# An expert layer on one core: weight splits in pairs, one branch a step, input halves one step on

## The chip, the core and the metric

The kernel runs on one core of a Trainium2 chip. The metric is the device time of one execution in microseconds (us); of several executions the median is taken. The core has five engines that work side by side: TensorE (PE, matrix products; PEld are its weight loads), VectorE (DVE), ScalarE (ACT), GpSimd (POOL) and SyncE (SP, which issues most DMAs). Each goes through its own instructions in order and waits on semaphores for the others.

## What is computed

A conditioned two-layer network, then a mixture of experts of which each token takes the best two of eight, and a residual:

```python
h = gelu(x @ fc1_w.T + fc1_b)                      # x: 2 x 1024 x 256, hidden 1024
c = concat([h @ fc2_w.T + fc2_b, h @ experts_w[indices].T + experts_b], -1)
S = sigmoid(c @ Wg);  G, I = top_k(S, 2)           # 2048 tokens, 8 experts
y = gelu(c @ W1[e] + b1[e]) @ W2[e] + b2[e]        # for the tokens of expert e, hidden 1024
out = x + sum over a token's two experts of G * y
```

## The kernel before

Products are made of two-part numbers: every float32 operand is split into a high part (fp32r, written by a copy of ScalarE) and a low part (the operand less its high part, a subtraction of VectorE), and TensorE adds up three products (`SPLITS`, L450).

The first third of the time is the conditioned network and the routing, in 8 units of 256 tokens; it ends near 140 us. Then come the expert units. The rows of one expert are cut in units of 256 rows; the last unit of an expert may have up to 384 ("wide", three tiles of 128). In this data there are 17, called U0 to U16 here. The hidden layer of 1024 has eight chunks of 128; a step is one chunk. In a step:

- TensorE makes the first product of the chunk, f (`unit_first`, L624 to L638, six matmuls, line L634), and, three chunks behind (`BACK`), the second product, s (L640 to L668, line L642). In `expert_unit` (L676) the order is f3, turn_x, s0, f4, s1, ... f7, s4, and then the next unit's f0, s5, f1, s6, f2, s7. So s0 to s7 here name the second products of one unit, and the next unit's f0 stands behind s4. turn_x (L475) transposes the next unit's input rows into `xps`. f0 waits for `xlo_done`, the low half of the turned input, and f of chunk c for the gelu of chunk c - 2 (`gelu_done` at C * v + c - 1), whose bank it takes.
- ScalarE (`expert_hidden`, L865) makes gelu g from the product (L774), the high part of it, hi_h (L780), and, where the unit says so, one chunk of the high part of the next expert's W1 (`closed`, the last unit of an expert) and of W2 (`opened`, the first unit), `split_hi`, L853 to L863. In steps 4 and 5 it copies the two halves of the next unit's turned input (`more`, L883; `hi_x_part`, L755). In step 6 it fetches the next unit's description from memory.
- VectorE (`expert_lows`, L1196 on) makes the low part of the chunk, lo_h (L925), the unit before's result (`expert_y`, steps 2 to 4), the capture of the next unit's gates (L1137, step 4), the low halves of the turned input (`lo_x_part`, L1176, steps 5 and 6; the first waits until both high halves are done) and the low parts of the weights (`split_lo`, L1186 and L1192).

Both engines run a conditional branch for W1 and one for W2 in each step, whether or not there is something to split. SyncE loads a unit's rows when the capture of the unit before is done (`load_unit`), and an expert's raw weights when the splits that last used their buffer are done (`load_raw`). GpSimd adds results into the output by indirect DMA.

What the units split: W1 and W2 in U0, U3, U4, U15; W2 alone in U1, U5, U9; W1 alone in U2, U8, U14; nothing in U6, U7, U10 to U13 and U16. Wide are U2, U3, U14, U15 and U16. U0 and U4 give TensorE one tile of second product instead of two.

Of the kernel before, what the change touches and what calls it, by code (L numbers as in the profile page):

```python
# [18 lines left out]
P = 128  # L19
# [5 lines left out]
ACT = mybir.ActivationFunctionType  # L25
# [10 lines left out]
def adaln_ffn(nc, x, itok, fc1_w, fc1_b, fc2_w, fc2_b, exp_w, exp_b, wg, w1, b1, w2, b2, out):  # L36
# [20 lines left out]
    PIECES = 4  # L57
# [14 lines left out]
    with ExitStack() as ctx:  # L72
# [294 lines left out]
        def _(pool):  # L367
# [25 lines left out]
            def split_first(m):  # L393
# [3 lines left out]
                for n in range(PIECES):  # L397
                    part = slice(n * KD * F // PIECES, (n + 1) * KD * F // PIECES)
                    nc.gpsimd.tensor_scalar(hi[:, part], wraw[m][:, 0, part], 1.0, 0.0, ALU.mult, ALU.add
                                            ).then_inc(w_hi[m], C // PIECES)  # L400
                for n in range(PIECES):
                    part = slice(n * KD * F // PIECES, (n + 1) * KD * F // PIECES)
                    hold(w_hi[m], (n + 1) * (C // PIECES))
                    done = nc.gpsimd.tensor_tensor(lo[:, part], wraw[m][:, 0, part], hi[:, part].bitcast(F32),
                                                   ALU.subtract)
# [337 lines left out]
        def _(act):  # L743
# [109 lines left out]
            def split_hi(m, e, c):  # L853

                slot = bass.ds(e % 2, 1)
                act.wait_ge(raw_landed[m], e * 16 + 16)
                if m == 0:
                    dst, src = w1s[:, 0, :, c * P:(c + 1) * P], wraw[0][:, slot, :].rearrange(
                        "p o (k f) -> p (o k) f", k=KD)[:, :, c * P:(c + 1) * P]  # L860
                else:
                    dst, src = w2s[:, slot, 0, c, :], wraw[1][:, slot, c * D:(c + 1) * D]
                nc.scalar.activation(dst, src, ACT.Copy).then_inc(w_hi[m], 1)  # L863

            def expert_hidden(i, e, opened, closed, n_rows):  # L865
                v = NV + i
                for c in range(C):
                    gelu(v, c, ACT.Gelu_apprx_tanh, biasT[:, bass.ds(e * C + (C + c), 1)], n_rows)
                    hi_h(v, c, n_rows)
                    if c in (4, 5):  # L870
                        more(i, c - 4)
                    if c == 6:
                        units_of.fetch(i + 1)
                    with act.If(closed > 0):
                        split_hi(0, e + 1, c)
                    with act.Else():
# [27 lines left out]
        def _(dve):  # L904
# [275 lines left out]
            def split_lo(m, e, c):  # L1180
                slot = bass.ds(e % 2, 1)
                dve.wait_ge(w_hi[m], C * e + (c + 1))
                if m == 0:
                    hi, lo = (w1s[:, h, :, c * P:(c + 1) * P] for h in range(2))
                    raw = wraw[0][:, slot, :].rearrange("p o (k f) -> p (o k) f", k=KD)[:, :, c * P:(c + 1) * P]
                    done = nc.vector.tensor_tensor(lo, raw, hi.bitcast(F32), ALU.subtract)  # L1186
                    if c in (C // 2 - 1, C - 1):
                        done.then_inc(w_ready[0], 1)
                else:
                    hi, lo = (w2s[:, slot, h, c, :] for h in range(2))  # L1190
                    raw = wraw[1][:, slot, c * D:(c + 1) * D]
                    done = nc.vector.tensor_tensor(lo, raw, hi.bitcast(F32), ALU.subtract)  # L1192
                    if c == C - 1:
                        done.then_inc(w_ready[1], 1)

            def expert_lows(i, e, opened, closed, n_rows, before=None):  # L1196

                for c in range(C):
# [5 lines left out]
                    if c == 4:  # L1204
# [11 lines left out]
                    with dve.If(closed > 0):  # L1216
                        split_lo(0, e + 1, c)
                    with dve.Else():
                        dve.nop()
                    with dve.If(opened > 0):  # L1220
                        split_lo(1, e + 1, c)
                    with dve.Else():
                        dve.nop()
# [51 lines left out]
```

## Time and profile before

| | us |
|---|---|
| median of 3 runs (436.64 to 438.47) | 436.71 |
| the profiled execution, own time | 435.04 |
| its span | 433.2 |
| PE busy | 370.2 (85%) |
| DVE busy | 236.9 (55%) |
| ACT busy | 256.3 (59%) |
| POOL busy | 116.8 (27%) |

The span is what the trace covers, from the first to the last instruction; the execution's own time has 1.8 us around it. Busy time is an average over stages that have different limits, so what a stage can gain is read from its waits. The groups of costliest instructions of the page are the two products of the experts (L634: 139.4 us, L642: 130.2 us).

### The profile page before, as it was taken

The numbers are of one execution on the slowest core, as the hardware profiler recorded it, in microseconds if no ns is written. First come the engines' busy times: TensorE is split into PE (matmuls) and PEld (weight loads), VectorE is DVE, ScalarE is ACT, GpSimd is POOL, SyncE is SP. The second block draws the span as 40 slices with busy tenths as digits, with TensorE's granted clock in tenths as the row PEclk, the third lists the DMA queues.
The fourth block names the chain that finished last, engine by engine and source line by source line (L and its number), as shares of the span: only waits on it lengthen the run. The fifth ranks groups of instructions, "written<-read, shape, count | busy, mean of one in ns | idle before, by whom it ended". The sixth has DMA issues, their size and how long they took to land.

```text
span 433.2 us, 12454 instructions
## 1 busy us (share of the span) xinstructions
PE 370.2 (85%) x2995; PEld 360.0 (83%) x2996; DVE 236.9 (55%) x686; ACT 256.3 (59%) x580; POOL 116.8 (27%) x108
## 2 busy tenths in 40 slices
PE   7899899999977476899985889898899999999960
PEld 6799899999876475899985888897789989999950
DVE  4454865565664425666767644466545444666530
ACT  4645566666410537777887756576765556787610
POOL 2241633333352000303214032211421122204061
PEclk9999999999998958999998989999999999999995
DMA  7963052211125853616574643317531233213042
GB/s 219 392 259 119 26 173 74 75 50 44 47 98 167 229 197 106 186 19 155 149 211 82 196 72 62 55 36 218 82 59 37 27 62 62 47 15 36 0 49 25
DMA packets 33354, 45.67 MB, mean 105 GB/s; under 512 B 2762, under 2 KB 29714, under 8 KB 33170
## 3 DMA queue, kind: packets, MB, share of 16 engines
q1 hardware_dynamic: 25072, 35.28, 25.8%
q0 software_dynamic: 7584, 9.85, 14.3%
q10 hardware_dynamic: 674, 0.24, 0.5%
q8 instruction: 12, 0.20, 0.2%
q14 instruction: 12, 0.10, 0.1%
HBM read 31.87 MB, written 15.59 MB: 110 GB/s over the span
## 4 chain that ended last, share of the span: by engine, by line
PE 57%; issue 13%; DVE 8%; ACT 7%; ACTq 3%; DVEq 3%; DMA 3%; SPq 1%; POOL 1%; POOLq 0%
PE hps L634 18%; PE yps L642 14%; PE yps L471 11%; PE hps L460 9%; ACT g L774 5%; PE xps L480 3%; ACT hT L780 2%; DMA cbias<-in_L_cond_experts_b 2%; DVE hT L925 2%; PE rL L526 1%; DVE xT L1176 1%; DVEq L1192 1%; DMA out_rows<-ysb,yidx 1%; ACTq L235 1%; POOL out_rows L443 1%
## 5 line engine op out<-in xcount | busy, mean ns | idle before, releaser
L634 PE MATMUL hps<-xT,w1s 128*128 (+1 forms) x816 | 139.4, 307 | 34.0 <-ACT g L774 12.4
L925 DVE TENSOR_TENSOR hT<-g,hT 128x256 fp32r<-128x256 f32 (+1 forms) x200 | 91.7, 462 | 112.4 <-ACT hT L780 110.5
L634 PEld LDWEIGHTS hps<-xT,w1s 128*128 128x128 f32 x816 | 118.7, 195 | 39.9 <-issue 37.3
L774 ACT ACTIVATE g<-hps,biasT 128x256 f32<-128x256 f32 (+1 forms) x200 | 99.2, 496 | 77.5 <-PE hps L634 37.8
L642 PE MATMUL yps<-w2s,hT 128*128 (+1 forms) x888 | 130.2, 286 | 1.7 <-DVE rows L1140 1.0
L428 POOL DMA_INDIRECT out_rows<-ysb,yidx x39 | 62.0, 1589 | 221.3 <-DVE yidx L1170 214.3
L642 PEld LDWEIGHTS yps<-w2s,hT 128*128 128x128 f32 x888 | 118.5, 193 | 2.5 <-issue 1.5
L780 ACT ACTIVATE hT<-g 128x256 fp32r<-128x256 f32 (+1 forms) x200 | 87.7, 439 | 27.5 <-PE yps L471 23.2
L471 PE MATMUL yps<-fc2T,hT 128*128 (+1 forms) x384 | 56.8, 289 | 1.4 <-DVE rows L948 1.3
L460 PE MATMUL hps<-xT,fc1T 128*128 128x256 f32 x384 | 55.1, 282 | 0.4 <-ACT g L774 0.4
L471 PEld LDWEIGHTS yps<-fc2T,hT 128*128 128x128 f32 x384 | 49.9, 188 | 2.0 <-issue 2.0
L460 PEld LDWEIGHTS hps<-xT,fc1T 128*128 128x128 f32 x384 | 49.3, 188 | 0.7 <-ACT g L774 0.6
L415 POOL DMA_INDIRECT expert_rows<-rows,idx x32 | 31.7, 990 | 51.7 <-DVE fillpos L990 44.1
L1192 DVE TENSOR_TENSOR w2s<-raw,w2s (+1 forms) x56 | 23.8, 425 | 22.6 <-issue 17.1
L863 ACT ACTIVATE w2s<-raw x56 | 23.4, 418 | 11.4 <-issue 7.6
L1186 DVE TENSOR_TENSOR w1s<-raw,w1s 128x256 fp32r<-128x256 f32 x56 | 23.9, 427 | 10.2 <-issue 6.2
L863 ACT ACTIVATE w1s<-raw 128x256 fp32r x56 | 23.0, 411 | 4.2 <-issue 4.0
L585 PE MATMUL yps<-ones 128*128 128x128 bf16 x136 | 16.8, 236 | 4.3 <-issue 3.1
L480 PE MATMUL xps<-ident,xu 128*128 128x128 f32 x134 | 20.2, 287 | 0.0
L1176 DVE TENSOR_TENSOR xT<-xps,xT 128x384 f32 (+1 forms) x32 | 17.8, 556 | 1.9 <-issue 1.6
L1140 DVE TENSOR_TENSOR rows<-yps,b2bc 128x256 f32<-128x256 f32 (+1 forms) x32 | 15.3, 483 | 4.4 <-PE yps L642 2.6
L480 PEld LDWEIGHTS xps<-ident,xu 128*128 128x128 f32 x134 | 16.7, 150 | 0.2
(133 smaller groups left out, 215.3 us busy)
## 6 DMA issues: line engine op xcount, KB each, us to landing
raw<-in_L_ffn_W SPq DMA_DIRECT2D x16, 1024.0 KB, 6.9
xu<-expert_rows SPq DMA_DIRECT2D x17, 397.5 KB, 3.3
expert_rows<-fill SPq DMA_DIRECT2D x8, 397.5 KB, 5.3
xu<-in_x SPq DMA_DIRECT2D x8, 256.0 KB, 2.8
raw<-in_L_cond_fc_w SPq DMA_DIRECT2D x3, 512.0 KB, 5.8
b2bc<-in_L_ffn_b SPq DMA_DIRECT2D x1, 1024.0 KB, 11.9
out_rows<-ysb,yidx POOLq DMA_INDIRECT x39
raw<-in_L_cond_fc_w SPq DMA_DIRECT2D x2, 256.0 KB, 7.3
```

The source lines that it names most:

```text
L415: pool.indirect_dma_start(xs[:, :], bass.IndirectOffsetOnAxis(ap=idx[q][:, k, j:j + 1], axis=0), xrow[q][:, j, :], None).then_inc(scattere ...
L428: pool.indirect_dma_start(out[:, :], bass.IndirectOffsetOnAxis(ap=yidx[:, j:j + 1], axis=0), ysb[:, j, :], None, compute_op=ALU.add).then_ ...
L460: mm = nc.tensor.matmul(hps[:, c % 2, 0:n_rows], w[:, a, k, c * P:(c + 1) * P], cols(b, k), start=(n == 0), stop=(n == 3 * KD - 1))
L471: mm = nc.tensor.matmul(yps[:, j, 0:width], hT[:, a, c, j * P:(j + 1) * P], w(b, c), start=(c == 0 and n == 0), stop=(c == C - 1 and n == 2))
L480: mm = nc.tensor.transpose(xps[:, k, j * P:(j + 1) * P], xu[:, j, k * P:(k + 1) * P], ident[:, :])
L634: mm = nc.tensor.matmul(hps[:, c % 2, 0:n_rows], w1s[:, a, k, c * P:(c + 1) * P], xT[:, bass.ds(v % 2, 1), b, k, 0:n_rows], start=(n == 0) ...
L642: mm = nc.tensor.matmul(yps[:, j, 0:D], hT[:, a, c, j * P:(j + 1) * P], w2s[:, bass.ds(slot, 1), b, c, :], start=(c == 0 and n == 0), stop ...
L774: nc.scalar.activation(g[:, c, 0:n_rows], hps[:, c % 2, 0:n_rows], func, bias=bias).then_inc(gelu_done, 1)
L780: nc.scalar.activation(hT[:, 0, c, 0:n_rows], g[:, c, 0:n_rows], ACT.Copy).then_inc(hhi_done, 1)
L863: nc.scalar.activation(dst, src, ACT.Copy).then_inc(w_hi[m], 1)
L925: nc.vector.tensor_tensor(hT[:, 1, c, 0:n_rows], g[:, c, 0:n_rows], hT[:, 0, c, 0:n_rows].bitcast(F32), ALU.subtract).then_inc(hsplit_done, 1)
L1192: done = nc.vector.tensor_tensor(lo, raw, hi.bitcast(F32), ALU.subtract)
```

## The change

Four edits, all in the expert units.

- Weights are split in pairs of chunks: 128x512 elements in one instruction in place of two of 128x256, W1 in odd steps (pair n in step 2n + 1), W2 in even steps. So each step has one branch on ScalarE and one on VectorE, where there were two. The semaphores `w_hi` count pairs.
- ScalarE's gelu no longer waits for the low part of the same chunk of the unit before (`hsplit_done`), nor its high part for that unit's second product (`s2_done`).
- The copies of the next unit's input halves move from ScalarE's steps 4 and 5 to 3 and 4, VectorE's low halves from 5 and 6 to 4 and 5, the capture from 4 to 3.
- GpSimd's first split counts the same pieces (still four), one each.

```diff
-    PIECES = 4
+    PIECES = C // 2
...
-            def split_hi(m, e, c):
+            def split_hi(m, e, n):
-                slot = bass.ds(e % 2, 1)
+                slot, at = bass.ds(e % 2, 1), slice(2 * n * P, (2 * n + 2) * P)
                 act.wait_ge(raw_landed[m], e * 16 + 16)
                 if m == 0:
-                    dst, src = w1s[:, 0, :, c * P:(c + 1) * P], wraw[0][:, slot, :].rearrange(
-                        "p o (k f) -> p (o k) f", k=KD)[:, :, c * P:(c + 1) * P]
+                    dst, src = w1s[:, 0, :, at], wraw[0][:, slot, :].rearrange("p o (k f) -> p (o k) f", k=KD)[:, :, at]
                 else:
-                    dst, src = w2s[:, slot, 0, c, :], wraw[1][:, slot, c * D:(c + 1) * D]
+                    dst = w2s[:, slot, 0, 2 * n:2 * n + 2, :].rearrange("p o c d -> p (o c d)")
+                    src = wraw[1][:, slot, 2 * n * D:(2 * n + 2) * D].rearrange("p o r -> p (o r)")
                 nc.scalar.activation(dst, src, ACT.Copy).then_inc(w_hi[m], 1)
...
                 for c in range(C):
-                    gelu(v, c, ACT.Gelu_apprx_tanh, biasT[:, bass.ds(e * C + (C + c), 1)], n_rows)
-                    hi_h(v, c, n_rows)
-                    if c in (4, 5):
-                        more(i, c - 4)
+                    act.wait_ge(s1_done, C * v + c + 1)
+                    nc.scalar.activation(g[:, c, 0:n_rows], hps[:, c % 2, 0:n_rows], ACT.Gelu_apprx_tanh,
+                                         bias=biasT[:, bass.ds(e * C + (C + c), 1)]).then_inc(gelu_done, 1)
+                    act.wait_ge(gelu_done, C * v + c + 1)
+                    nc.scalar.activation(hT[:, 0, c, 0:n_rows], g[:, c, 0:n_rows], ACT.Copy).then_inc(hhi_done, 1)
+                    if c in (3, 4):
+                        more(i, c - 3)
                     if c == 6:
                         units_of.fetch(i + 1)
-                    with act.If(closed > 0):
-                        split_hi(0, e + 1, c)
-                    with act.Else():
-                        act.nop()
-                    with act.If(opened > 0):
-                        split_hi(1, e + 1, c)
-                    with act.Else():
-                        act.nop()
+                    if c % 2:
+                        with act.If(closed > 0):
+                            split_hi(0, e + 1, c // 2)
+                        with act.Else():
+                            act.nop()
+                    else:
+                        with act.If(opened > 0):
+                            split_hi(1, e + 1, c // 2)
+                        with act.Else():
+                            act.nop()
...
-            def split_lo(m, e, c):
-                dve.wait_ge(w_hi[m], C * e + (c + 1))
+            def split_lo(m, e, n):
+                dve.wait_ge(w_hi[m], PIECES * e + (n + 1))
...
-                    if c == 4:
+                    if c == 3:
                         with dve.If(units - i > 1):
                             capture(i + 1)
...
-                    if c in (5, 6):
+                    if c in (4, 5):
                         with dve.If(units - i > 1):
-                            lo_x_part(NV + i + 1, (NV + i + 1) % 2, c - 5)
+                            lo_x_part(NV + i + 1, (NV + i + 1) % 2, c - 4)
```

VectorE's `split_lo` and its branches take the pairs in the same way as `split_hi`. On ScalarE, in the body for units of two tiles, this stands in step 4 before: gelu, the high part, then the first input half (L759) behind its own branch.

```order
L772 REGISTER_ALU
L221 REGISTER_ALU [waits s1_done]
L774 ISA [waits hsplit_done]
L774 ACTIVATE g<-hps,biasT 128x256
L780 ACTIVATE hT<-g 128x256 [waits s2_done,gelu_done]
L884 REGISTER_ALU
L884 COMPARE_AND_BRANCH
L757 REGISTER_ALU
L759 ISA [waits s1_done,tr_done]
L759 ACTIVATE xT<-xps 128x384
```

Now, in step 3 of the same body, and with the one branch of that step (W1) behind it:

```order
L870 REGISTER_ALU
L871 ISA [waits s1_done]
L871 ACTIVATE g<-hps,biasT 128x256
L874 ACTIVATE hT<-g 128x256 [waits gelu_done]
L891 REGISTER_ALU
L891 COMPARE_AND_BRANCH
L757 REGISTER_ALU
L759 ISA [waits s1_done,tr_done]
L759 ACTIVATE xT<-xps 128x384
...
L880 COMPARE_AND_BRANCH
...
L863 ACTIVATE w1s<-raw 128x2x256
```

The input half stands one step earlier, one waiting instruction ahead of gelu is gone, and the split behind it is a pair. On VectorE, same body, the second low half of the turned input (L1176) stood behind lo_h of step 6:

```order
L1192 TENSOR_TENSOR w2s<-raw,w2s 128x256
L1220 UNCONDITIONAL_BRANCH
L1222 UNCONDITIONAL_BRANCH
L924 REGISTER_ALU
L925 TENSOR_TENSOR hT<-g,hT 128x256 [waits hhi_done]
L1210 COMPARE_AND_BRANCH
L1176 ISA x2
L1176 TENSOR_TENSOR xT<-xps,xT 128x384
```

Now both halves (L1183) stand in steps 4 and 5, with the W2 pair of step 4 between them:

```order
L1177 COPY yidx<-meta 128x3
L1217 COMPARE_AND_BRANCH
...
L1183 TENSOR_TENSOR xT<-xps,xT 128x384
...
L1199 TENSOR_TENSOR w2s<-raw,w2s 128x512
...
L932 TENSOR_TENSOR hT<-g,hT 128x256 [waits hhi_done]
L1217 COMPARE_AND_BRANCH
L1183 ISA x2
L1183 TENSOR_TENSOR xT<-xps,xT 128x384
```

The second half is behind lo_h of step 5 in place of step 6. Counted over the whole program, ScalarE has 364 rows in place of 484 and VectorE 648 in place of 808; TensorE's order is the same.

## Rows read from the trace of the kernel before

**Rows 1.** TensorE's waits from 140 us on: who, for whom; total us, times, longest.

```profile
PE hps L634 <- ACT g L774: 12.4, 14, 3.7
PE hps L634 <- DVE xT L1176: 10.5, 7, 2.7
```

**Rows 2.** Order of time, TensorE, plain hand-overs: start us, us, instruction, idle before.

```profile
266.35 0.98 PE L634 MATMUL hps<-xT,w1s 128*128 x6 [0.87 <-ACT g L774]
...
277.40 0.87 PE L634 MATMUL hps<-xT,w1s 128*128 x6
278.11 0.85 PE L642 MATMUL yps<-w2s,hT 128*128 x6
279.85 0.98 PE L634 MATMUL hps<-xT,w1s 128*128 x6 [0.88 <-ACT g L774]
...
363.33 1.31 PE L634 MATMUL hps<-xT,w1s 128*128 x6 [0.86 <-ACT g L774]
```

**Rows 3.** Order of time, VectorE, U7: lo_h of chunks 5 and 6, second half.

```profile
276.94 0.43 DVE L925 TENSOR_TENSOR hT<-g,hT 128x256 fp32r<-128x256 f32 x1 [0.62 <-ACT hT L780]
...
278.43 0.42 DVE L925 TENSOR_TENSOR hT<-g,hT 128x256 fp32r<-128x256 f32 x1 [0.28 <-ACT hT L780]
278.81 0.56 DVE L1176 TENSOR_TENSOR xT<-xps,xT 128x384 f32 x1
```

**Rows 4.** Order of time, ScalarE, U7: hi_h of chunk 3, gelu 4, first half.

```profile
272.75 0.42 ACT L780 ACTIVATE hT<-g 128x256 fp32r<-128x256 f32 x1
274.28 0.47 ACT L774 ACTIVATE g<-hps,biasT 128x256 f32<-128x256 f32 x1 [1.11 <-PE hps L634]
...
275.24 0.49 ACT L759 ACTIVATE xT<-xps 128x384 f32 x1
```

**Rows 5.** Order of time, TensorE: f0 behind U0, U3, U4, U8, U9, U15.

```profile
166.83 1.11 PE L634 MATMUL hps<-xT,w1s 128*128 x6 [2.71 <-DVE xT L1176]
...
217.67 0.98 PE L634 MATMUL hps<-xT,w1s 128*128 x6 [0.48 <-DVE xT L1176]
...
235.70 1.60 PE L634 MATMUL hps<-xT,w1s 128*128 x6 [3.67 <-ACT g L774]
...
293.96 0.98 PE L634 MATMUL hps<-xT,w1s 128*128 x6 [1.52 <-DVE xT L1176]
...
309.22 0.98 PE L634 MATMUL hps<-xT,w1s 128*128 x6 [1.78 <-DVE xT L1176]
...
397.98 1.30 PE L634 MATMUL hps<-xT,w1s 128*128 x6 [0.43 <-DVE xT L1176]
```

**Rows 6.** Groups by shape, ScalarE and VectorE: busy us, mean ns, idle before.

```profile
L863 ACT ACTIVATE w1s<-raw 128x256 fp32r x56 | 23.0, 411 | 4.2 <-issue 4.0
L759 ACT ACTIVATE xT<-xps 128x384 f32 x32 | 15.5, 483 | 0.4
L805 ACT ACTIVATE fc2T<-yps 128x512 fp32r<-128x512 f32 x6 | 3.6, 598 | 4.6 <-PE yps L499 4.6
...
L1186 DVE TENSOR_TENSOR w1s<-raw,w1s 128x256 fp32r<-128x256 f32 x56 | 23.9, 427 | 10.2 <-issue 6.2 <-ACT w1s L863 2.7
...
L1018 DVE TENSOR_TENSOR fc2T<-yps,fc2T 128x512 fp32r<-128x512 f32 x6 | 4.1, 682 | 0.0
```

**Rows 7.** Order of time, ScalarE: gelus 2 and 3 of U4, gelu 6 of U8.

```profile
224.24 0.48 ACT L774 ACTIVATE g<-hps,biasT 128x256 f32<-128x256 f32 x1
...
226.03 0.47 ACT L774 ACTIVATE g<-hps,biasT 128x256 f32<-128x256 f32 x1
...
291.61 0.47 ACT L774 ACTIVATE g<-hps,biasT 128x256 f32<-128x256 f32 x1 [0.18 <-issue]
```

**Rows 8.** Busy time by stretch: length, each engine's busy us, PEclk, DMA share, GB/s.

```profile
235.70:240.00 4.30, 4.30 (x23) 4.30 (x24) 2.43 (x6) 2.68 (x8) 0.99 (x1) 0.60 0.67 71
...
251.80:256.40 4.60, 4.58 (x25) 4.58 (x26) 1.62 (x5) 2.84 (x7) 1.55 (x1) 0.63 0.52 58
...
296.00:364.00 68.00, 61.15 (x500) 58.85 (x499) 33.79 (x89) 43.30 (x98) 17.28 (x11) 1.00 0.38 80
```

**Rows 9.** Order of time, TensorE: f3 of U1, behind the one-tile unit U0.

```profile
173.29 0.97 PE L634 MATMUL hps<-xT,w1s 128*128 x6 [1.44 <-issue]
```

More of the change, by code:

```diff
@@ L399, in split_first @@
                     nc.gpsimd.tensor_scalar(hi[:, part], wraw[m][:, 0, part], 1.0, 0.0, ALU.mult, ALU.add
-                                            ).then_inc(w_hi[m], C // PIECES)
+                                            ).then_inc(w_hi[m], 1)
                 for n in range(PIECES):
                     part = slice(n * KD * F // PIECES, (n + 1) * KD * F // PIECES)
-                    hold(w_hi[m], (n + 1) * (C // PIECES))
+                    hold(w_hi[m], n + 1)
                     done = nc.gpsimd.tensor_tensor(lo[:, part], wraw[m][:, 0, part], hi[:, part].bitcast(F32),
@@ L1178, in lo_x_part @@
                     done.then_inc(xlo_done, 1)
-            def split_lo(m, e, c):
-                slot = bass.ds(e % 2, 1)
-                dve.wait_ge(w_hi[m], C * e + (c + 1))
+            def split_lo(m, e, n):
+                slot, at = bass.ds(e % 2, 1), slice(2 * n * P, (2 * n + 2) * P)
+                dve.wait_ge(w_hi[m], PIECES * e + (n + 1))
                 if m == 0:
-                    hi, lo = (w1s[:, h, :, c * P:(c + 1) * P] for h in range(2))
-                    raw = wraw[0][:, slot, :].rearrange("p o (k f) -> p (o k) f", k=KD)[:, :, c * P:(c + 1) * P]
+                    hi, lo = (w1s[:, h, :, at] for h in range(2))
+                    raw = wraw[0][:, slot, :].rearrange("p o (k f) -> p (o k) f", k=KD)[:, :, at]
                     done = nc.vector.tensor_tensor(lo, raw, hi.bitcast(F32), ALU.subtract)
-                    if c in (C // 2 - 1, C - 1):
+                    if n % 2:
                         done.then_inc(w_ready[0], 1)
                 else:
-                    hi, lo = (w2s[:, slot, h, c, :] for h in range(2))
-                    raw = wraw[1][:, slot, c * D:(c + 1) * D]
+                    hi, lo = (w2s[:, slot, h, 2 * n:2 * n + 2, :].rearrange("p o c d -> p (o c d)") for h in range(2))
+                    raw = wraw[1][:, slot, 2 * n * D:(2 * n + 2) * D].rearrange("p o r -> p (o r)")
                     done = nc.vector.tensor_tensor(lo, raw, hi.bitcast(F32), ALU.subtract)
-                    if c == C - 1:
+                    if n == PIECES - 1:
                         done.then_inc(w_ready[1], 1)
@@ L1215, in expert_lows @@
                         units_of.fetch(i + 1)
[L1216 to L1223, printed above, removed]
+                    if c % 2:
+                        with dve.If(closed > 0):
+                            split_lo(0, e + 1, c // 2)
+                        with dve.Else():
+                            dve.nop()
+                    else:
+                        with dve.If(opened > 0):
+                            split_lo(1, e + 1, c // 2)
+                        with dve.Else():
+                            dve.nop()
             def expert_unit(i, e, this, before=None):
```

## The prediction

> **What bounds the kernel now.** I read the waits of TensorE first, over the expert stretch (140 us to the end) [rows 1]. TensorE is the busiest engine, and nearly all that it waits there, 22.9 us in 21 waits, stands ahead of a first product (f) and is put down to ScalarE's gelu (12.4) or to VectorE's xT (10.5). The second view is the order of time on TensorE around one hand-over from unit to unit [rows 2]: f7 starts at 277.40, s4 0.71 us later at 278.11, and the next unit's f0 should follow after another 0.71, at 278.82. It starts at 279.85. The view names gelu as releaser, but in the code f0 waits for the gelu of chunk 6, not 7, and for xlo_done, VectorE's second half of the turned input. That half ends at 278.81 + 0.56 = 279.37 [rows 3], and f0 follows 0.48 later; in five of the six hand-overs of [rows 5] the view itself says xT. So I take every hand-over wait as one for the input halves: six of 0.84 to 0.88 us in units that split nothing (U6, U7, U10 to U13; first and last in [rows 2]), and those of the splitting units in [rows 5]: 2.71 (U0 to U1), three of 1.78 to 1.80 behind U1, U5 and U9 (the last stands there), 3.67 behind U4, 1.52 behind U8, and 0.48 and 0.43 behind the wide units U3 and U15. The wide units otherwise keep TensorE full.
>
> **Halves one step earlier, plain units.** Take U7. ScalarE's idle time ahead of g4 (274.28) is 1.11 us, and hi_h of chunk 3 starts at 272.75 and takes 0.42 [rows 4, 6]. The transposes follow f3 on TensorE, f4 stands behind them, and so g4 could not run earlier anyway: the first half (0.48 [rows 6]) fits into that idle time, and its wait for tr_done holds up nothing that could have run. The second half then stands where the first stood, 275.24. VectorE's low halves come after chunks 4 and 5: lo_h of chunk 5 is at 276.94, a half follows its lo_h by 0.38 (278.43 to 278.81) and takes 0.56, so the input is split at 277.88, and with the same 0.48 TensorE could start at 278.36. It is ready at 278.82. The wait goes, with 0.46 us to spare, and f0 gains 279.85 - 278.82 = 1.03 us, of which 0.11 is the longer first group after a wait (0.98 against 0.87 [rows 2]). Next in line is gelu 7 (before f1): it needs no more than it has now. **6 x 1.03 = 6.2 us.** The capture moves with it, 0.18 us on VectorE, and waits for rows that the transposes have already used; SP's next load of rows, which waits for the capture, starts a step earlier.
>
> **Wide units.** 0.48 + 0.43 + 2 x 0.11 = **1.1 us**; their low halves move by a whole step of about 2 us.
>
> **Pairs.** Two splits of 128x256 cost ScalarE 2 x 0.41 = 0.82, one of 128x512 I put at 0.60 from the 128x512 copies out of PSUM [rows 6]: 0.22 saved a pair. No row shows such a copy out of SBUF, so the ends are 0.82 (nothing saved) and 0.41. On VectorE 2 x 0.43 becomes 0.68 by the same kind of row, ends 0.86 and 0.43. A branch that is not taken shows 0.18 us ahead of g where ScalarE is the bound [rows 7]; half of them go. In the plain units these savings lie beside TensorE's work and are worth nothing.
>
> U8 (W1 only): from chunk 4 to the next unit's g0 ScalarE goes from one instruction to the next ([rows 7] has the gelu of chunk 6 there), so after the input wait is gone f1 and f2 wait for gelu. ScalarE sheds two pairs and two untaken branches there, 0.44 + 0.36, and 0.3 in the first step of U9: **1.1 us**, less than the 1.52 of the wait.
>
> U1, U5, U9 (W2 only): the low half now comes after lo_h of chunk 5, but a W2 pair of VectorE (0.68) stands between the two halves. ScalarE's chunk 5 ends about when that pair does; lo_h 0.42, the half 0.56 and the 0.48 behind it leave about 0.6 us of the 1.78 as a wait. **3 x 1.3 = 3.9 us** with the restart.
>
> U0 and U4 (both splits): ScalarE is the bound all through; a step takes 226.03 - 224.24 = 1.79 [rows 7], a pair of steps 3.58. Afterwards it is two gelus (0.47), two copies (0.42), two pairs (0.60) and some 0.1 of branches: 3.1 to 3.2, so 4 x 0.42 = 1.7 us less a unit. The input wait (2.71, 3.67) is then mostly replaced by waits for gelu 7 and the next g0. To U4 comes 0.5 that ScalarE gains in U3 and TensorE cannot use there. And the clock: after the 3.67 us TensorE ran 4.30 us at 0.60 of its speed, mostly at 1.2 GHz, the lower of its two levels, and after the 1.80 behind U5 4.60 us at 0.63 [rows 8]. At full speed these stretches are 1.7 us shorter each. With the waits cut to about 1.1 and 0.6 I take 1.4 of each, and 0.4 behind U0, where gelu bounds the stretch anyway. U0: 1.7 + 0.4, U4: 1.7 + 0.5 + 1.4, together **5.7 us**; U5's clock **1.4 us**.
>
> The Trainium skill ("TensorE: Matmul & The Clock Gate", part 1) has the clock set by how busy the array has lately been, which is why shorter waits should keep it up. The trace agrees at U4 and U5, but the equal wait behind U9 lies in a stretch granted 1.00 throughout [rows 8]. If no clock comes back, the sum loses 1.4 + 1.4 + 0.4 = 3.2 us and gives 420.5.
>
> **The dropped waits** save ScalarE a sequencer instruction ahead of each gelu. They were long satisfied (a unit old), and I price them at nothing; the bound above is 0.1 us in the last unit's chain. The first product of a chunk is behind the second product that read the old one, so no new order arises.
>
> **Sum.** 6.2 + 1.1 + 1.1 + 3.9 + 5.7 + 1.4 = 19.4 us. The profiled execution took 435.04 (a span of 433.2 and 1.8 around it), the median of the runs is 436.71, 0.4% above it; I subtract from the median: **417.3 us**. What stays: the code gaps on TensorE, of which the 1.44 at U1's f3 is one [rows 9], the routing half, and the tail after the last product.
>
> **Rivals.**
> *ScalarE and VectorE keep the splitting units.* If a pair costs twice a chunk (no saving) and the low half still comes late behind the W2 pair, U0, U4 and U8 lose their 1.7, 1.7 and 0.4, the W2 units about half of 3.9, and the clock stays low: 19.4 - 3.8 - 2 - 3.2 = 10.4, 426. Half of that is 422. For it: VectorE lags ScalarE in U4 and the two engines hand over at each pair. Against: the 128x512 rows. Chance 0.18.
> *The view's releaser is right:* the six plain waits end with gelu 7. Then only ScalarE's lighter steps 5 to 7 move f0, by about 0.4 each, and the sum is 6 x 0.6 = 3.6 less: 421. Against: the count in the code, and the xT rows of [rows 5]. Chance 0.07.
> *More goes:* all 22.9 us of [rows 1], the slow stretches (3.4) and the restarts (14 x 0.11): 27.8, 409. ScalarE's load in U0 and U4 speaks against it. Chance 0.09.
> *Slower, by code loading.* ScalarE's and VectorE's loops now lie differently, and the branch targets with them. TensorE shows what a jump can cost: 1.44 us of "issue" when the loop comes back to the two-tile body after a one-tile unit [rows 9]. One such gap a unit on the engine that is the bound would add 17 x 1.44 = 24.5 us to 417.3: 442. It decides from 19.4 / 1.44, some 14 of 17 units. Against: both loop bodies get shorter (ScalarE's program goes from 484 to 364 rows, VectorE's from 808 to 648), and no gap of that size stands on ScalarE within the loop today. Chance 0.04. The Trainium skill ("Runtime: NRT & Kernel Launch", Instruction fetch mechanics) says that a taken branch to code outside the loaded pages stalls for a fetch; by that rule fewer and shorter branches should rather help.
> *No change:* the halves are early, but another wait of the same length stands behind them (gelu 7 ahead of f1 in every unit). For the plain units the 0.46 to spare speaks against it. Chance 0.04, 436.
>
> **How the numbers follow.** The forecast, 412 to 421, has 0.58. The range for 8 in 10 reaches into the first three rivals: 411 to 425; about 0.05 lies below it, 0.06 above in the first two, and 0.08 in the last two. A measurement can tell about 0.5% (2.2 us) from no change: faster 0.92, within 0.04, slower 0.04.
>
> **What would show it.** In the new trace, the plain hand-overs without a wait ahead of f0 and a unit period of about 12.4 us instead of 13.5; W2 units with some 0.6 us of wait; 128x512 splits near 0.60 (ScalarE) and 0.68 (VectorE); steps of about 1.6 us in U4 instead of 1.79; the granted clock at 1.00 behind U4 and U5. I am wrong if the plain waits remain, if gelu takes their place, or if gaps of "issue" appear on ScalarE or VectorE inside the loop.

## The result, and the profile after

The changed kernel takes **410.06 us** (median of 4 runs, 408.89 to 412.24), the kernel before on the same chip 437.59 (4 runs, 436.64 to 439.95): ratio 0.937, 95% interval 0.931 to 0.943. The gain is 27.5 us where 19.4 were predicted, and the time lies 0.9 us below the predicted range.

The page of the profiled execution, first its busy times, then the two products of the experts:

```profile
span 410.5 us, 11422 instructions
PE 365.1 (89%) x2995; PEld 358.2 (87%) x2996; DVE 227.1 (55%) x630; ACT 244.2 (59%) x524; POOL 119.6 (29%) x108
...
L634 PE MATMUL hps<-xT,w1s 128*128 (+1 forms) x816 | 135.3, 301 | 16.4 <-issue 8.3
L642 PE MATMUL yps<-w2s,hT 128*128 (+1 forms) x888 | 127.6, 282 | 0.5 <-DVE hT L932 0.5
```

ScalarE has 56 instructions less (28 pairs of W1 and 28 of W2 in place of twice as many), and TensorE's idle time ahead of first products has fallen to 16.4 us. The waits of TensorE over the expert stretch (who for whom; total us, times, longest), against [rows 1]:

```profile
PE hps L634 <- issue: 8.3, 5, 5.1
PE hps L634 <- ACT g L871: 5.1, 6, 1.4
...
PE hps L634 <- DVE xT L1183: 2.3, 3, 1.2
```

Of 22.9 us for gelu and xT, 7.4 are left. A hand-over of unsplit units, U11 to U12, in order of time on TensorE (start, length, instruction, idle time ahead): f7, s4, f0, and later s7 and f3 of U12:

```profile
315.63 0.85 PE L634 MATMUL hps<-xT,w1s 128*128 x6
316.31 0.87 PE L642 MATMUL yps<-w2s,hT 128*128 x6
317.02 0.87 PE L634 MATMUL hps<-xT,w1s 128*128 x6
...
320.52 0.85 PE L642 MATMUL yps<-w2s,hT 128*128 x6
321.29 0.98 PE L634 MATMUL hps<-xT,w1s 128*128 x6
```

f0 follows s4 by 0.71 us, with no wait, where [rows 2] has 0.84 to 0.88. And f3 follows s7 by 0.77, where 1.05 stood before (326.53 to 327.58, at U11's start): a second gap that the prediction didn't speak of. VectorE ahead of that f0 (lo_h of chunk 5, then the second input half), to set beside [rows 3]:

```profile
314.83 0.43 DVE L932 TENSOR_TENSOR hT<-g,hT 128x256 fp32r<-128x256 f32 x1
315.23 0.56 DVE L1183 TENSOR_TENSOR xT<-xps,xT 128x384 f32 x1
```

The input is split at 315.79, and f0 starts 1.23 later. The half has 0.75 us to spare over the 0.48 of a hand-over.

What still waits on TensorE in the splitting units: f0, f1, f2 and f3 of U1, f0 and f3 of U5, f0 of U6 (beside [rows 5] and [rows 9]; f7 of U4 with 0.28 and f2 of U5 with 0.63 are not shown):

```profile
167.08 0.98 PE L634 MATMUL hps<-xT,w1s 128*128 x6 [0.52 <-DVE xT L1183]
...
168.83 1.02 PE L634 MATMUL hps<-xT,w1s 128*128 x6 [0.42 <-ACT g L871]
...
171.11 0.97 PE L634 MATMUL hps<-xT,w1s 128*128 x6 [0.90 <-ACT g L871]
...
173.88 0.97 PE L634 MATMUL hps<-xT,w1s 128*128 x6 [1.44 <-ACT g L871]
...
228.89 0.99 PE L634 MATMUL hps<-xT,w1s 128*128 x6 [1.17 <-DVE xT L1183]
...
234.80 0.97 PE L634 MATMUL hps<-xT,w1s 128*128 x6 [1.44 <-ACT g L871]
...
243.34 0.99 PE L634 MATMUL hps<-xT,w1s 128*128 x6 [0.61 <-DVE xT L1183]
```

The granted clock behind U4's and U5's hand-overs (length, busy us of PE, PEld, DVE, ACT, POOL, PEclk, DMA share, GB/s), where [rows 8] has 0.60 and 0.63:

```profile
228.90:233.00 4.10, 3.47 (x26) 3.26 (x27) 2.60 (x6) 3.41 (x8) 3.49 (x3) 1.00 0.58 64
...
243.30:248.00 4.70, 4.48 (x36) 4.29 (x36) 2.14 (x5) 2.96 (x8) 3.00 (x2) 1.00 0.71 78
```

The first of these two does not repeat in every execution. Two runs below, e4_halves_pairs and e4_again, are of one and the same kernel. Behind U4 their f0 waits 1.18 and 1.17 us, and the stretch that follows has the granted clock at 0.58 in the one, mostly the lower level (1.2 GHz), and at 1.00 (2.4 GHz) in the other:

```profile
227.30:231.40 4.10, 4.10 (x21) 4.10 (x22) 2.60 (x6) 3.33 (x8) 3.49 (x3) 0.58 0.59 64
```

```profile
230.41:234.51 4.10, 3.48 (x26) 3.26 (x27) 2.60 (x6) 3.33 (x8) 3.49 (x3) 1.00 0.58 64
```

U5, into which that stretch reaches, takes 13.81 us in the first and 13.27 in the second.

And the wider splits, grouped by shape (count, busy us, mean ns, idle ahead), ScalarE and VectorE:

```profile
L863 ACT ACTIVATE w1s<-raw 128x512 fp32r x28 | 17.5, 626 | 0.3 <-issue 0.2
...
L1193 DVE TENSOR_TENSOR w1s<-raw,w1s 128x512 fp32r<-128x512 f32 x28 | 19.3, 691 | 6.7 <-ACT w1s L863 3.9 <-issue 1.8
```

0.63 and 0.69 us where 0.60 and 0.68 were taken.

Where the 22.7 us between the spans (433.2, 410.5) lie: unit by unit, from one gelu 0 to the next, against the sum of the prediction. (The stretch ahead of U0 took 3.7 us longer in this profiled execution. U0's gelu 0 starts between 143.8 and 147.5 us in the profiles of this study, in no order of their edits there.)

| | predicted | measured |
|---|---|---|
| U6, U7, U10 to U13 (unsplit) | 6.2 | 8.2 |
| U8 (W1 only) | 1.1 | 2.3 |
| U1, U5, U9 (W2 only), with the clock behind U5 | 5.3 | 8.0 |
| U0, U4 (both), with the clock behind U4 | 5.7 | 6.1 |
| U2, U3, U14 to U16 and the tail | 1.1 | 1.9 |
| sum | 19.4 | 26.4 |

(Some 0.8 of the clock behind U4 shows in U5, since U4's slow stretch reached past U5's gelu 0.) Every group gave more, U0 and U4 only a little. Each column comes from one profiled execution, and U1 is the row to distrust: in a second profile of the same kernel (after_again) it takes 14.67 us instead of 13.06, with the granted clock at 0.57 behind its f3 (173.55 to 177.55) where 1.00 stood here. With it the W2 group would have 6.4 instead of 8.0. The unsplit units repeat to 0.04 us, and their 2.0 us above the forecast need a cause that no wait of the list names.

### The profile page after: what moved, and what is told of

Same layout as the page of the kernel before. It is cut to its first block, busy times and chain, and to the rows that moved or that the text cites. A ratio compares the mean times of both kernels' runs of the same rounds, so it can differ in the third digit from the quotient of the medians.

```text
span 410.5 us, 11422 instructions
## 1 busy us (share of the span) xinstructions
PE 365.1 (89%) x2995; PEld 358.2 (87%) x2996; DVE 227.1 (55%) x630; ACT 244.2 (59%) x524; POOL 119.6 (29%) x108
## 4 chain that ended last, share of the span: by engine, by line
PE 71%; DMA 8%; issue 6%; DVE 5%; SPq 2%; POOL 2%; ACT 2%; DVEq 1%; POOLq 1%; ACTq 1%
PE hps L634 22%; PE yps L642 20%; PE hps L460 11%; PE yps L471 11%; PE xps L480 3%; DMA out_rows<-ysb,yidx 3%; DMA raw<-in_L_cond_fc_w 2%; DMA raw<-in_L_ffn_W 2%; DMA expert_rows<-fill 1%; PE yps L499 1%; PE rL L526 1%; ACT g L871 1%; POOL out_rows L443 1%; POOL out_rows L428 1%; SPq L323 1%
## 5 line engine op out<-in xcount | busy, mean ns | idle before, releaser
L634 PE MATMUL hps<-xT,w1s 128*128 (+1 forms) x816 | 135.3, 301 | 16.4 <-issue 8.3
L634 PEld LDWEIGHTS hps<-xT,w1s 128*128 128x128 f32 x816 | 115.4, 190 | 20.6 <-issue 18.5
L871 ACT ACTIVATE g<-hps,biasT 128x256 f32<-128x256 f32 (+1 forms) x136 | 68.4, 503 | 60.8 <-PE hps L634 58.2
L874 ACT ACTIVATE hT<-g 128x256 fp32r<-128x256 f32 (+1 forms) x136 | 61.1, 450 | 4.3
L460 PE MATMUL hps<-xT,fc1T 128*128 128x256 f32 x384 | 58.5, 294 | 0.0
L460 PEld LDWEIGHTS hps<-xT,fc1T 128*128 128x128 f32 x384 | 52.8, 201 | 0.0
L780 ACT ACTIVATE hT<-g 128x256 fp32r<-128x256 f32 x64 | 26.6, 417 | 23.5 <-PE yps L471 23.5
L774 ACT ACTIVATE g<-hps,biasT 128x256 f32<-128x256 f32 x64 | 30.2, 473 | 13.0 <-PE hps L460 12.5
L1199 DVE TENSOR_TENSOR w2s<-raw,w2s (+1 forms) x28 | 19.4, 694 | 11.0 <-ACT w2s L863 8.9
L1193 DVE TENSOR_TENSOR w1s<-raw,w1s 128x512 fp32r<-128x512 f32 x28 | 19.3, 691 | 6.7 <-ACT w1s L863 3.9
L863 ACT ACTIVATE w2s<-raw x28 | 17.7, 632 | 5.3 <-issue 3.9
L1183 DVE TENSOR_TENSOR xT<-xps,xT 128x384 f32 (+1 forms) x32 | 17.8, 555 | 1.5 <-issue 0.9
```

Of the source, the lines that this page charges most:

```text
L460: mm = nc.tensor.matmul(hps[:, c % 2, 0:n_rows], w[:, a, k, c * P:(c + 1) * P], cols(b, k), start=(n == 0), stop=(n == 3 * KD - 1))
L634: mm = nc.tensor.matmul(hps[:, c % 2, 0:n_rows], w1s[:, a, k, c * P:(c + 1) * P], xT[:, bass.ds(v % 2, 1), b, k, 0:n_rows], start=(n == 0) ...
L774: nc.scalar.activation(g[:, c, 0:n_rows], hps[:, c % 2, 0:n_rows], func, bias=bias).then_inc(gelu_done, 1)
L780: nc.scalar.activation(hT[:, 0, c, 0:n_rows], g[:, c, 0:n_rows], ACT.Copy).then_inc(hhi_done, 1)
L871: nc.scalar.activation(g[:, c, 0:n_rows], hps[:, c % 2, 0:n_rows], ACT.Gelu_apprx_tanh, bias=biasT[:, bass.ds(e * C + (C + c), 1)]).then_i ...
L874: nc.scalar.activation(hT[:, 0, c, 0:n_rows], g[:, c, 0:n_rows], ACT.Copy).then_inc(hhi_done, 1)
```

## The experiments

**The parts alone.** First the input halves and the capture, moved in the kernel before (on VectorE the capture from step 4 to 3, the low halves from 5 and 6 to 4 and 5):

```diff
-                    if c in (4, 5):
-                        more(i, c - 4)
+                    if c in (3, 4):
+                        more(i, c - 3)
...
-                    if c == 4:
+                    if c == 3:
                         with dve.If(units - i > 1):
                             capture(i + 1)
...
-                            lo_x_part(NV + i + 1, (NV + i + 1) % 2, c - 5)
+                            lo_x_part(NV + i + 1, (NV + i + 1) % 2, c - 4)
```

> The kernel before with only the input halves and the capture moved one step; chunks, branches and waits as before. Theory (the hand-over wait is the gain): the six plain hand-overs lose their wait (0.84 to 0.88 us) as in the full change, together some 8 us, the wide ones 1, and the splitting units part of theirs: 11 to 15 us less than before, over half of the full change's 27. Rival (lighter ScalarE is the gain: fewer instructions and branches): at most 6 us less, and waits for xT or gelu of the old size remain ahead of f0.

Measured: 428.79 us beside 437.62, ratio 0.983 (0.977 to 0.988): 8.8 us, less than the theory's and more than the rival's. An unsplit unit (U11) fell from 13.50 to 12.61 us, by 0.89, about the 0.87 of the wait, and the view shows what came next. ScalarE's gelus 6 and 7 of U11 and gelu 0 of U12, then TensorE's s7 and f3:

```profile
330.99 0.47 ACT L774 ACTIVATE g<-hps,biasT 128x256 f32<-128x256 f32 x1 [0.37 <-PE hps L634]
332.78 0.47 ACT L774 ACTIVATE g<-hps,biasT 128x256 f32<-128x256 f32 x1 [0.87 <-DVE hT L925]
334.65 0.48 ACT L774 ACTIVATE g<-hps,biasT 128x256 f32<-128x256 f32 x1 [0.94 <-DVE hT L925]
```

```profile
336.19 0.87 PE L642 MATMUL yps<-w2s,hT 128*128 x6
337.52 0.74 PE L634 MATMUL hps<-xT,w1s 128*128 x4 [0.46 <-issue]
```

TensorE now waits 0.46 at f3, the top of its loop. And ScalarE "waits" 0.9 us ahead of gelu 7 and gelu 0 for a low part of VectorE that was made a whole unit, 12 us, earlier. That part cannot be what ScalarE waits for. The trace also keeps the records of ScalarE's sequencer, the part of an engine that takes its instructions in order, waits and branches. They fill the stretch: behind the high part of chunk 7, at 333.29, come the step's two branches, the branches and register reads of the loop turn and the two waits, up to 334.59, and gelu 0 starts at 334.65.

Then the pairs and the single branch, on ScalarE and on VectorE, with the halves and the waits as before:

```diff
-                    with act.If(closed > 0):
-                        split_hi(0, e + 1, c)
...
-                    with act.If(opened > 0):
-                        split_hi(1, e + 1, c)
...
+                    if c % 2:
+                        with act.If(closed > 0):
+                            split_hi(0, e + 1, c // 2)
...
+                    else:
+                        with act.If(opened > 0):
+                            split_hi(1, e + 1, c // 2)
...
```

> The kernel before with only the pairs and the one branch a step; input halves in the old steps, waits kept. Theory: plain hand-overs keep a wait of about 0.8 us; U0 and U4, where ScalarE is the bound, gain about 2 each, the other splitting units some 0.5 each: 4 to 9 us less than before. Rival (lighter ScalarE is the gain): 15 us or more less.

Measured: 425.55 us, ratio 0.972 (0.968 to 0.977), 12.1 us: between the theory's number and the rival's. An unsplit unit gains 0.24 even with the input halves in their old place (13.26 us).

Then the dropped waits alone (gelu waits for s1_done and hsplit_done, hi_h for gelu_done and s2_done), and the change without this edit:

```diff
-                    gelu(v, c, ACT.Gelu_apprx_tanh, biasT[:, bass.ds(e * C + (C + c), 1)], n_rows)
-                    hi_h(v, c, n_rows)
+                    act.wait_ge(s1_done, C * v + c + 1)
+                    nc.scalar.activation(g[:, c, 0:n_rows], hps[:, c % 2, 0:n_rows], ACT.Gelu_apprx_tanh,
+                                         bias=biasT[:, bass.ds(e * C + (C + c), 1)]).then_inc(gelu_done, 1)
+                    act.wait_ge(gelu_done, C * v + c + 1)
+                    nc.scalar.activation(hT[:, 0, c, 0:n_rows], g[:, c, 0:n_rows], ACT.Copy).then_inc(hhi_done, 1)
```

> The kernel before with only ScalarE's two implied waits dropped. Theory: satisfied waits cost a sequencer instruction that lies beside other work: 0 to 1 us less, within the noise. Rival (the waits sat on ScalarE's path at each gelu): 0.05 us or more at each of 136 gelus, 5 us or more less.

> The changed kernel with the two waits put back: halves moved, pairs, one branch. Theory: within 1 us of the changed kernel, 26 to 28 us less than before. Rival (the dropped waits pay once the rest is gone): 3 us or more slower than the changed kernel.

Measured: 435.01 us alone, ratio 0.995 (0.992 to 0.998), 2.6 us, between the two forecasts; and 413.21, ratio 0.946 (0.942 to 0.950), for the change without them, 3.1 above the 410.06 of the kernel after, which was timed apart. Both point to waits that are long satisfied and still not free; the runs further down put a number on it. Three parts alone make 23.5 us; the whole makes 27.5, so they help each other.

**Instruction size or branch?** Two instructions of 128x256 under the one branch of a step, for W1 and W2, on ScalarE and VectorE:

```diff
-                            split_hi(0, e + 1, c // 2)
+                            split_hi(0, e + 1, c - 1)
+                            split_hi(0, e + 1, c)
...
-                            split_hi(1, e + 1, c // 2)
+                            split_hi(1, e + 1, c)
+                            split_hi(1, e + 1, c + 1)
...
```

> The kernel after, but each pair of chunks is split by two instructions of 128x256 under the one branch of the step, on ScalarE and on VectorE; so the branches are halved and the instructions are not. Theory (the branches, and not the size of the instruction, make the unsplit units faster): an unsplit unit takes 12.05 us as after, where 12.58 stood with only the halves moved; the splitting units lose what ScalarE pays for two copies of 0.41 in place of one of 0.63, some 1.5 us in U4, 1 in U0, 0.5 each in U1, U5, U8 and U9, together 3 to 4 us: 413 to 414 us. Rival (the saving is in the wider instructions): unsplit units stay near 12.4 to 12.6 us and the whole goes to 418 to 420.

Measured: 409.48 us, ratio 0.939 (0.934 to 0.944), the same as the change. An unsplit unit takes 11.99 us. The splits by shape show the old instruction, two for one:

```profile
L863 ACT ACTIVATE w1s<-raw x28: 614/632/638, 150.0 to 375.4; 128x512 fp32r x28
```

```profile
L863 ACT ACTIVATE w1s<-raw x56: 399/402/421, 147.1 to 374.1; 128x256 fp32r x56
```

(The first of the kernel after, the second of this one; shortest, median and longest ns.) The 3 to 4 us that two copies in place of one were to cost did not come. U4, which is the same to 0.01 us in both profiles of the kernel after, is 0.43 longer here. U1 and U5 are 0.35 and 0.65 longer, but two profiles of one kernel differ there by as much (U1 by 1.61, U5 by 0.54, the latter between e4_halves_pairs and e4_again). What is left of it in the whole is too small to see. So the pairs' worth lies in the branch.

On which engine? One more branch a step on ScalarE alone (shown), and in the other run on VectorE alone, in place of the single branch:

```diff
+                    with act.If(closed > 0):
+                        if c % 2:
+                            split_hi(0, e + 1, c // 2)
+                        else:
+                            act.nop()
...
+                    with act.If(opened > 0):
+                        if c % 2:
+                            act.nop()
+                        else:
+                            split_hi(1, e + 1, c // 2)
...
```

> The kernel after, but ScalarE runs both branches (W1 and W2) in each step, as before; VectorE has one. The splits stay in pairs. Theory (ScalarE's second branch delays the gelu that the loop turn of TensorE hangs on): an unsplit unit rises from 12.05 to about 12.4 us, the others by 0.2 to 0.4, the whole to 414 to 416 us. Rival (VectorE's branches, or none, matter): 12.05 stays and the whole is at 410.

> The kernel after, but VectorE runs both branches in each step, as before; ScalarE has one. Theory (VectorE's time in a step lies beside TensorE's): an unsplit unit stays within 0.1 of 12.05 us, the whole at 410 to 412 us. Rival (VectorE's branch is the one that is paid, since the low half of the input and the low part of chunk 7 come behind it): an unsplit unit at about 12.4 us, the whole at 414 to 416.

Measured: 413.78 us, ratio 0.950 (0.945 to 0.955), with an unsplit unit at 12.37; and 409.63, 0.942 (0.935 to 0.950), with 12.03. It is ScalarE's branch. Its gelus 6, 7 and 0 at U11's end, first in the kernel after, then with the second branch:

```profile
315.24 0.47 ACT L871 ACTIVATE g<-hps,biasT 128x256 f32<-128x256 f32 x1 [0.49 <-PE hps L634]
316.79 0.48 ACT L871 ACTIVATE g<-hps,biasT 128x256 f32<-128x256 f32 x1 [0.63 <-PE hps L634]
318.44 0.48 ACT L871 ACTIVATE g<-hps,biasT 128x256 f32<-128x256 f32 x1 [0.72 <-PE hps L634]
```

```profile
316.07 0.47 ACT L871 ACTIVATE g<-hps,biasT 128x256 f32<-128x256 f32 x1 [0.45 <-PE hps L634]
317.79 0.47 ACT L871 ACTIVATE g<-hps,biasT 128x256 f32<-128x256 f32 x1 [0.79 <-PE hps L634]
319.59 0.48 ACT L871 ACTIVATE g<-hps,biasT 128x256 f32<-128x256 f32 x1 [0.88 <-PE hps L634]
```

From gelu 6 to gelu 0 it is 3.20 and 3.52 us: two more branches, 0.32, or 0.16 each. The sequencer's records say the same: an untaken branch is one compare-and-branch there, and the next instruction starts 0.16 us behind it (318.30, 318.46 and 318.62 in step 7). The Trainium skill ("Advanced Engine Details and Errata", Control Flow Timing) gives some 108 ns for a compare-and-branch; by that figure two would take about 0.22 us, as an estimate, and these rows show 0.32.

**How much is a satisfied wait?** The kernel after, the same with the two waits, and with four, timed on the same chip. The edit from two to four:

```diff
+                    act.wait_ge(hsplit_done, C * (v - 1) + c)
                     gelu(v, c, ACT.Gelu_apprx_tanh, biasT[:, bass.ds(e * C + (C + c), 1)], n_rows)
+                    act.wait_ge(s2_done, C * (v - 1) + c)
                     hi_h(v, c, n_rows)
```

> The kernel after once more, on the same chip as the next two, so that the price of ScalarE's waits is read side by side. Both theories: 409 to 411 us.

> The kernel after with the two implied waits put back ahead of each gelu and each high part, once more. Theory (a wait that is long satisfied still costs ScalarE a sequencer instruction ahead of the work): 411.5 to 413.5 us, some 2 to 3 above the kernel after, an unsplit unit at 12.2 against 12.05. Rival (the 3 us were the spread of the runs, the waits are free): within 1 us of the kernel after.

> The kernel after with the two implied waits put back and one more of each kind that is just as long satisfied (VectorE's and TensorE's work for the chunk before the one already waited for, of the unit before): four satisfied waits in a step where the kernel after has none. Theory (each costs): again 1.5 to 3 us above the kernel with two, 414 to 416 us, an unsplit unit at about 12.35. Rival (free): as with two, or as the kernel after.

Measured: 410.34, 412.12 and 414.25 us; ratios 0.938 (0.936 to 0.941), 0.942 (0.939 to 0.945) and 0.947 (0.944 to 0.950). Two waits a step cost 1.8 us by the medians, two more another 2.1; the intervals of neighbours overlap, those of the first and the last do not. U11 grows with them: 12.05 (12.01 in the second profile), 12.21 and 12.42 us. With four:

```profile
318.69 0.47 ACT L774 ACTIVATE g<-hps,biasT 128x256 f32<-128x256 f32 x1 [0.30 <-PE hps L634]
320.38 0.48 ACT L774 ACTIVATE g<-hps,biasT 128x256 f32<-128x256 f32 x1 [0.71 <-DVE hT L931]
322.20 0.47 ACT L774 ACTIVATE g<-hps,biasT 128x256 f32<-128x256 f32 x1 [0.85 <-DVE hT L931]
```

The way from gelu 6 to gelu 0 takes 3.51 us, with two 3.33, with none 3.20. Four and eight added waits lie on it, so each costs 0.03 to 0.04.

**The loop through two engines.** The same three starts in each trace, at the turn from U11 to U12, with f3 of U12 and U11's length:

| kernel | gelu 6 to gelu 0 | gelu 0 to f3 | unit |
|---|---|---|---|
| before | 3.67 | 3.38 | 13.50 |
| pairs alone | 3.62 | 3.40 | 13.26 |
| waits dropped alone | 3.53 | 3.49 | 13.25 |
| halves alone | 3.66 | 2.87 | 12.61 |
| after, four waits added | 3.51 | 2.87 | 12.42 |
| after, second branch on ScalarE | 3.52 | 2.85 | 12.37 |
| halves and pairs | 3.33 | 2.85 | 12.22 |
| after | 3.20 | 2.85 | 12.05 |

Where the halves are early, f3 comes 2.85 to 2.87 us behind gelu 0, whatever else was changed, and the unit's length moves nearly one for one with ScalarE's way from gelu 6 to gelu 0. The code gives the path: gelu 6 follows f6, ScalarE goes at its own pace through steps 6 and 7 and its loop turn to gelu 0, TensorE's f2 waits for gelu 0, and f2, s7, the turn of TensorE's loop and f3 are issued behind that wait. In the first three rows f0 was late by the input, and so was all behind it.

```profile
L634 PEldq FUSED_REGOPS  x5: 46/46/93, 318.9 to 321.1; - x5
L724 PEldq COMPARE_BRANCH  x1: 213/213/213, 320.2 to 320.2; - x1
L727 PEldq COMPARE_BRANCH  x1: 208/208/208, 320.6 to 320.6; - x1
L730 PEldq COMPARE_BRANCH  x2: 70/120/169, 319.9 to 320.9; - x2
```

The first L634, at 318.95, is f2's wait; gelu 0 ends at 318.92. From there register reads and branches follow one another, at most 0.3 us from start to start, through f2, s7 and the loop turn, to f3's own wait at 321.14, for a gelu 1 that had ended at 319.92. f3 starts at 321.29. With the halves alone the same records run from 335.16 to 337.46, and f3 starts at 337.52. So one cycle of an unsplit unit is 2.85 us from gelu 0 to f3, 5.99 on TensorE from f3 to gelu 6, and 3.20 on ScalarE from gelu 6 to the next gelu 0: the 12.05 of U11, with 0.01 of rounding. Of the 1.45 us that U11 gained, the halves gave 0.89 and ScalarE's shorter way the other 0.56.

**TensorE's loop.** The gaps of "issue" at U0 (5.06 and 2.47 us), and the 1.44 at f3 of U1 and U5, both behind one-tile units. One body fewer:

```diff
                 with pe.Else():
-                    with pe.If(n_tiles > 1):
-                        expert_unit(i, e, e_next, next_tiles, 2)
-                    with pe.Else():
-                        expert_unit(i, e, e_next, next_tiles, 1)
+                    expert_unit(i, e, e_next, next_tiles, 2)
```

> The kernel after without the body of TensorE for units of one tile: U0 and U4 run the body for two tiles and make a second product more, whose rows nobody uses (8 x 3 matmuls, about 2.8 us of TensorE each, in units that ScalarE bounds). Theory (the 1.44 us ahead of f3 of U1 and U5, the same in every run so far, are the way back into the two-tile body's code, which the kernel pays after each one-tile unit): both gaps go, U0 and U4 keep their length, 407 to 408 us. Rival (the gap is a wait for gelu 1 and stays) : 410, or 411 to 413 where the added matmuls of U0 and U4 are not covered by ScalarE.

Measured: 402.52 us, ratio 0.924 (0.918 to 0.931), 7.5 us less than the change by the medians, 6 by the two ratios, more than the theory said. Three rows of TensorE, the longest gap left in U0, f3 of U1 behind a late gelu, and an unsplit unit's f3 (U12's), then ScalarE's W2 split in U1:

```profile
151.78 0.64 PE L642 MATMUL yps<-w2s,hT 128*128 x4 [0.49 <-issue]
...
165.41 1.65 PE L634 MATMUL hps<-xT,w1s 128*128 x6 [4.00 <-ACT g L868]
...
312.29 0.85 PE L634 MATMUL hps<-xT,w1s 128*128 x6
```

```profile
164.23 0.63 ACT L860 ACTIVATE w2s<-raw  x1 [4.25 <-DMA raw<-in_L_ffn_W]
```

No 1.44 is left, and U4 takes 14.16 us (14.06 in the kernel after), so ScalarE hides the added products. The two long gaps of U0 are down to 0.23 and 0.49, but more than half of that is given back: U1 now waits 4.00 for expert 2's raw W2. An unsplit unit takes 11.83 us, with f3 0.69 behind s7, TensorE without a gap: the inner test and the jump past its `Else` are gone from the loop turn, and f3's wait stands 1.83 us behind f2's where it stood 2.19 behind.

The theory's cause holds for U0 and not for the 1.44. In the kernel after, U0's first gap is the jump into the one-tile body, and one instruction transfer lies in it, as one lies in the second gap (the DMA row is for 151.5 to 153.8):

```profile
L730 PEldq COMPARE_BRANCH  x1: 4057/4057/4057, 150.9 to 150.9; - x1
```

```profile
q8 instruction: 1, 0.02, 4.9%
```

The Trainium skill ("Runtime: NRT & Kernel Launch", Instruction fetch mechanics) has a taken branch to code outside the loaded pages wait for a fetch; these rows agree. But in the gaps ahead of f3 of U1 and of U5 (172.4 to 173.9 and 233.3 to 234.8) no instruction transfer lies. There the one-tile body ends with a wait of TensorE for its own last product (`y0_done`, L666):

```profile
L666 PEldq EVENT_SEMAPHORE  x1: 51/51/51, 172.5 to 172.5; - x1
```

s7 starts at 171.92, takes 0.52, and the wait is over at 172.48. Only then does the loop turn begin, with nothing left to run beside it, and f3 starts at 173.88. U5 has the same wait at 233.40 and its f3 at 234.80. Taking out the body took out this wait too, so the run by itself does not tell the two causes apart; the records do.

**The load that then is late.** This run keeps the edit before and adds one. SyncE issued expert 2's raw weights behind its wait for the fills of the row lists; here they come ahead of it, and in the loop those of expert e + 3 behind expert e's units, which keeps the order of the others:

```diff
                 fill_tail(e)
+            for m in range(2):
+                load_raw(2, m)
             sp.wait_ge(tail_filled[1], 16 * (E - NEAR))
...
-                for m in range(2):
-                    load_raw(e + 2, m)
                 with sp.Fori(lo + 2, hi + 2) as i:
                     load_unit(i)
...
-            with sp.Fori(0, E - 2) as e:
+            with sp.Fori(0, E - 3) as e:
                 during(e)
+                for m in range(2):
+                    load_raw(e + 3, m)
+            during(E - 3)
```

> The kernel after without the body for one tile (as the run before that has this edit alone), and SyncE loads the raw weights of expert 2 ahead of its wait for the fills of the row lists, where they stood behind it; the later loads keep their place. What was seen: without the code gaps in U0 the first W2 split of U1 waits 4.25 us for that load, and TensorE 4.00 behind it. Theory (the load is late only because of its place in the queue): the 4.00 go for the most part, U1 at 14 to 15 us instead of 18.5, the whole at 398 to 400. Rival (the load is bound by the transfers, or it delays the rows of U1 and U2): 402 to 404 us.

Measured: 399.97 us, ratio 0.915 (0.912 to 0.917). On the same chip the kernel after took 410.34, so this is 10.4 us faster than it, and the fastest of the study; against the run before (402.52, ratio 0.924) the load's new place is worth 2.5 us by the medians and 4 by the ratios. The wait is not gone: ScalarE, then TensorE, in U1:

```profile
163.74 0.63 ACT L863 ACTIVATE w2s<-raw  x1 [1.92 <-DMA raw<-in_L_ffn_W]
```

```profile
164.92 0.98 PE L637 MATMUL hps<-xT,w1s 128*128 x6 [1.69 <-ACT g L871]
```

4.25 became 1.92, and U1 went from 18.47 to 14.02 us.

## Why the prediction was right and where it was wrong

- **The input halves: right in mechanism.** The wait at f0 was the input's and not gelu's, as argued against the name in the view: moving the halves alone took 0.89 us from an unsplit unit (1.03 predicted), the rival with the view's releaser falls, and f0 has more to spare than the 0.46 foreseen. "Next in line is gelu 7 ... it needs no more than it has now" failed: next was f3, behind gelu 0, and f3's gap of 0.18 to 0.39 us, which stood in the trace of the kernel before (327.58, 314.08), was priced nowhere.
- **"In the plain units these savings lie beside TensorE's work and are worth nothing": the step that failed.** ScalarE looked idle there, but its idle time ahead of gelus 7 and 0 was its sequencer at work, on a path that closes through TensorE's loop turn. One untaken branch a step was worth 0.32 us in an unsplit unit (12.37 against 12.05), and some 4 us in the whole. Of the 1.45 us that U11 gained, 0.56 are this kind of saving.
- **"The dropped waits ... I price them at nothing": failed.** They are worth 1.8 us by the medians (410.34 against 412.12), and four a step 3.9 (414.25), for the same reason.
- **The pairs' 0.22 us a pair: right as durations, wrong as the source.** 0.63 replaces 2 x 0.40, which is 0.17, but the same split by single chunks under one branch costs nothing that shows in the whole. The gain put down to instructions was that of branches.
- **W2 units: "about 0.6 us of the 1.78 as a wait".** It stayed only behind U5 (0.61); behind U1 and U9 no wait of 0.4 us or more is left. With ScalarE's steps shorter, the three units gave 8.0 instead of 5.3, or 6.4 with U1 as the second profile has it.
- **U8:** f1 and f2 were to wait for gelu; no such wait shows, and 2.3 us came instead of 1.1.
- **U0 and U4:** 6.1 against 5.7. U4's hand-over still waits 1.17, about the 1.1 predicted; the steps, put at about 1.6, take 1.34 to 2.13 us, 1.76 on the mean (gelus 4 to 6 stand at 224.06, 225.88 and 227.22: 1.82 with an input half between, 1.34 without).
- **The clock: right in this trace, behind U4 in part by luck.** It stands at 1.00 behind U4 and U5 in both profiles of the kernel after. Behind U4, though, the wait of about 1.2 us that stays was followed by 0.58 in one of two profiles of the same kernel (e4_halves_pairs). The price was too high as well: U5 is 0.54 us longer there, where 1.4 were taken.
- **"TensorE shows what a jump can cost: 1.44 us": misread.** It is the one-tile body's wait for its own last product, with the loop turn behind it. The jump with an instruction transfer in it, at U0, took 4.06 us.
- **The rivals.** No code gap appeared on ScalarE or VectorE. "More goes" named nearly the time (409) but not the way: 7.4 us of gelu and xT waits are still there, and the difference came from loop turns that were no wait of the list.

What stays open: of the 7 us by which the units gave more than the sum, some 5 lie in the splitting and the wide units. The path above is shown for the unsplit units only, and U0, U1 and U5 differ by 0.5 to 1.6 us between two profiles of one kernel, so that these 5 us are not divided by cause.

## What to carry to other kernels

Before an engine's control work is priced at nothing because the engine is idle, follow the cycle once around the loop: here an idle ScalarE carried TensorE's loop turn, and a branch or a satisfied wait ahead of the last gelus counted in full. A wait whose named releaser was done long ago was here the engine's own sequencer, and its records, which the order of time leaves out, can be asked for by line. And when several bodies share a loop, try one fewer: the rarely used body cost two long gaps at its first use, a wait for its own last product at each use, and two branches in every unit.

## What the runs showed that was not expected

- A branch that is not taken costs ScalarE 0.16 us and a satisfied wait 0.03 to 0.04, visible in the whole as some 4 us (a branch a step, 413.78 against 409.48 to 410.34) and 3.9 us (four waits a step, 414.25 against 410.34).
- VectorE paid nothing visible for the same branch (12.03 against 12.05 an unsplit unit).
- Successive copies on ScalarE overlap their neighbours: the 128x512 split takes 0.63 us, but a gelu behind it starts 0.54 after it (148.56 to 149.10 in U0).
- Taking out TensorE's body for one tile gave it more products to make, and the kernel gained 6 to 7.5 us.
